# Layer-0 edge stage of a two-layer graph network: column halves and quarters on TensorE, small work moved off GpSimd

### What is the reference?

```python
def _tp(x0, x1, y0, y1, w000, w011, w101, w110):
    out0 = (einsum('eu,ev,uvw->ew', x0, y0, w000) + INV_SQRT3 * einsum('euk,evk,uvw->ew', x1, y1, w110)) / sqrt(fan0)
    out1 = (einsum('eu,evk,uvw->ewk', x0, y1, w011) + einsum('euk,ev,uvw->ewk', x1, y0, w101)) / sqrt(fan1)
    return (out0, out1)
...
xj0, xj1 = _split(node_features[col])             # 64 scalars, 32 vectors of 3
m0, m1 = _tp(xj0, xj1, e0, e1, wm000, wm011, wm101, wm110)
d0, d1 = _lin(xj0, xj1, lm0, lm1)
agg = segment_sum(_merge(m0 + d0, m1 + d1), row, num_segments=N)
a0, a1 = _split(agg)
x0, x1 = _split(node_features)
u0, u1 = _tp(x0, x1, a0, a1, wu000, wu011, wu101, wu110)
ud0, ud1 = _lin(x0, x1, lu0, lu1)
return node_features + _merge(u0 + ud0, u1 + ud1)
```

### What was edited?

- `prep` jobs A0, A1 and X1 and all `sums` are written as two matmuls, one for each half of the output partitions (`HALVES`, `SPLIT`).
- Each group sum's three units are matmuls of 32 columns into `acc1[32k:32k+32]`, put one behind the other at one slot (`SEL_AT`).
- The order within a slot and the slots themselves change: `z` fills and transposes first, then `x1` fills, sums and the other jobs, then the contractions, with units of four slots gathered at one or two (`W_AT`, `W_SPLIT`).
- Five products of edge attributes with features go from GpSimd (5 instructions a batch) to ScalarE (20 a batch, `scale_edges`). The sum over `k` in `xsum` goes away: the message weight `msg_s` is repeated three times, and the contraction runs over 96 rows instead of 32.
- The row indices go from GpSimd (6 small instructions) to VectorE (3, at slots 21 to 23); `gap` is computed once for all edges.

```diff
+W_AT = {1: 4, 2: 3, 3: 5, 5: 9, 6: 9, 7: 9, 8: 9}
+W_SPLIT = {7: 1, 8: 1}
+SEL_AT = {0: (8, 8, 8), 4: (11, 11, 11)}
-    _at = _base + {1: 3, 2: 4, 3: 5, 5: 7, 6: 8, 7: 9, 8: 10}.get(_p, 0)
-            _at = _base + ((5, 5, 6) if _p == 0 else (10, 10, 11))[_k]
...
-SUM_AT = [4, 6, 8, 10]
-PREP_AT = [12, 16, 17, 18, 19, 20, 21, 22, 23, 24, 28, 29, 30, 31, 32, 33]
-LOW_AT = [14, 26]
+SUM_AT = [3, 7, 9, 12]
+PREP_AT = [13, 15, 16, 18, 19, 20, 21, 22, 23, 24, 26, 27, 28, 30, 32, 34]
+LOW_AT = [13, 30]
+ROW_AT = [21, 22, 23]
+SCALE_AT = 9
...
+        HALVES = (slice(0, 64), slice(64, 128))
+        SPLIT = ((0, 64), (64, P))
...
-                m = pe.matmul(bk[:, 0:W], sel_rep[:, :], stk[:, q, k, :], start=True, stop=True)
+                for c in HALVES:
+                    m = pe.matmul(bk[c, 0:W], sel_rep[:, c], stk[:, q, k, :], start=True, stop=True)
...
-                pe.matmul(bk[:, 0:W], msg_a[:, :], xeT[:, 0, :], start=True, stop=False)
-                m = pe.matmul(bk[:, 0:W], msg_s[:, :], xsumT[:, :], start=False, stop=True)
+                for c in HALVES:
+                    pe.matmul(bk[c, 0:W], msg_a[:, c], xeT[:, 0, :], start=True, stop=False)
+                for c in HALVES:
+                    m = pe.matmul(bk[c, 0:W], msg_s[:, c], xpeT[:, :], start=False, stop=True)
...
-                    m = pe.matmul(o, eq[0:P, q, t, :], accs[0:P, t, :], start=True, stop=True)
+                    for lo, hi in SPLIT:
+                        m = pe.matmul(bk[lo:hi, cols], eq[0:P, q, t, lo:hi], accs[0:P, t, :], start=True, stop=True)
...
-                row = M0 - 4 * g - (32 if k == 2 else 0)
-                m = pe.matmul(acc1[at, 0:W], sel_w[:, row:row + M0], pz[:, g % 2, k, :],
+                at, row = slice(32 * k, 32 * k + 32), M0 - 4 * g
+                m = pe.matmul(acc1[at, 0:W], sel_w[:, row:row + 32], pz[:, g % 2, k, :],
                               start=(u in OPENS), stop=(u in CLOSES))
...
+        def scale_edges(b, q):
+            for t in range(T):
+                by = [ea4[0:P, q, t, k:k + 1] for k in range(4)]
+                for k in range(3):
+                    act.activation(xe[0:P, t, 1 + k, 0:64], xd[0:P, t, 0:M0], ACT.Copy, scale=by[k])
+                act.activation(xe[0:P, t, 0, 0:64], xd[0:P, t, 0:M0], ACT.Copy, scale=by[3])
+                m = act.activation(xe[0:P, t, 1:4, 64:96], xd[0:P, t, M0:D].rearrange("p (u k) -> p k u", k=3), ACT.Copy, scale=by[3])
+            m.then_inc(scaled, 1)
```

More of the change, by code:

```diff
@@ L75 @@
     _p, _base = _j % 9, _j - _j % 9
-    _at = _base + {1: 3, 2: 4, 3: 5, 5: 7, 6: 8, 7: 9, 8: 10}.get(_p, 0)
     if _s[0] == "x0":
-        UNITS += [(_at, 0, _j, "w", _s[1] + _h, "x0", _x0 % RX0, _h) for _h in range(2)]
+        UNITS += [(_base + W_AT[_p] + _h * W_SPLIT.get(_p, 0), 0, _j, "w", _s[1] + _h, "x0", _x0 % RX0, _h) for _h in range(2)]
         X0_RING[_j] = _x0 % RX0
@@ L81 @@
     elif _s[0] == "x1":
-        UNITS += [(_at, 0, _j, "w", 4 * GROUPS + _s[1 + _h][0], "x1", _x1 % RX1, _h) for _h in range(2)]
+        UNITS += [(_base + W_AT[_p] + _h * W_SPLIT.get(_p, 0), 0, _j, "w", 4 * GROUPS + _s[1 + _h][0], "x1", _x1 % RX1, _h)
+                  for _h in range(2)]
         X1_RING[_j] = _x1 % RX1
@@ L92 @@
 LAST_UNIT = {u[2]: n for n, u in enumerate(UNITS)}
[L93 to L96, removed]
+WALK = [sorted([(0, n) for n, u in enumerate(UNITS) if u[0] - NSLOT == _j] + [(1, n) for n, u in enumerate(UNITS) if u[0] == _j],
+               key=lambda w: (UNITS[w[1]][1], w)) for _j in range(NSLOT)]
+assert max(u[0] for u in UNITS) < 2 * NSLOT
+COLUMN, _c = {}, 0
+for _, _n in [w for part in WALK for w in part]:
+    _c = 1 - _c if UNITS[_n][3] == "w" else _c
+    COLUMN[_n] = _c if UNITS[_n][3] == "w" else UNITS[_n][5]
 W_UNITS = [n for n, u in enumerate(UNITS) if u[3] == "w"]
 SEL_UNITS = [n for n, u in enumerate(UNITS) if u[3] == "sel"]
-OPENS = {next(n for n in part if COLUMN[n] == c) for part in (W_UNITS, SEL_UNITS) for c in range(2)}
-CLOSES = {max(n for n in part if COLUMN[n] == c) for part in (W_UNITS, SEL_UNITS) for c in range(2)}
-J_X0, J_STK, J_XE, J_S, J_A0, J_A1, J_X1 = 0, 1, 4, 8, 9, 10, 13
+OPENS = {next(n for n in part if COLUMN[n] == c) for part in (W_UNITS, SEL_UNITS) for c in {COLUMN[n] for n in part}}
+CLOSES = {max(n for n in part if COLUMN[n] == c) for part in (W_UNITS, SEL_UNITS) for c in {COLUMN[n] for n in part}}
+J_X0, J_STK, J_XE, J_S, J_X1, J_A0, J_A1 = 0, 1, 4, 8, 9, 12, 13
 NPREP = 16
@@ L105 @@
 NJOB = NPREP + NSUM
-SUM_AT = [4, 6, 8, 10]
-PREP_AT = [12, 16, 17, 18, 19, 20, 21, 22, 23, 24, 28, 29, 30, 31, 32, 33]
-LOW_AT = [14, 26]
+SUM_AT = [3, 7, 9, 12]
[3 more added lines that the diff above has]
+SCALE_AT = 9
 X0_OUT = 7
 UPD_PARTS = 20
+assert SUM_AT[-1] < PREP_AT[0] and max(u[0] for u in UNITS) - NSLOT < UNITS[0][0]
 PASSED = []
@@ L164, in layer0_edges @@
     msg_a = sb("msg_a", [128, 128])
-    msg_s = sb("msg_s", [M1, 128])
+    msg_s = sb("msg_s", [V3, 128])
     msg_k = sb("msg_k", [128, 128])
@@ L190, in layer0_edges @@
     one = sb("one", [128, 1])
-    later = sb("later", [128, T])
     junk = sb("junk", [128, P])
-    gap = sb("gap", [128, T])
+    gap = sb("gap", [128, RE])
     move = sb("move", [128, T])
-    rowf = sb("rowf", [128, T])
     row = sb("row", [128, 2, T], I32)
     xeT = sb("xeT", [128, 4, W])
-    xsumT = sb("xsumT", [M1, W])
+    xpeT = sb("xpeT", [V3, W])
     stk = sb("stk", [V3, 2, 3, W], BF16)
@@ L271, in layer0_edges @@
     casts = sem("casts")
-    row_steps = sem("row_steps")
+    scaled = sem("scaled")
+    dup_made = sem("dup_made")
+    rows_made = sem("rows_made")
     cnt_ready = sem("cnt_ready")
@@ L388, in main @@
             if more2:
-                hold(sp, op_steps, b * 10 + 10)
+                hold(sp, op_steps, b * 3 + 3)
+                hold(sp, scaled, b + 1)
                 load(b + 2, q)
@@ L467, in split_rest @@
                                ALU.subtract).then_inc(op_steps, 1)
[L470 to L493, removed]
+        def edge_products(b, q):
+            hold(pool, op_steps, b * 3 + 2)
+            pool.tensor_tensor(xpe[0:P], xd[0:P, :, M0:D].rearrange("p t (u k) -> p t k u", k=3),
+                               ea4[0:P, q, :, 0:3].unsqueeze(3).to_broadcast([P, T, 3, M1]), ALU.mult).then_inc(op_steps, 1)
@@ L495, in duplicates @@
         def duplicates(b, q):
             hold(pool, eq_ready, b + 1)
+            hold(pool, cnt_ready, b * T + T)
             pool.tensor_tensor(dup[0:P, :, :], eq[0:P, q, :, :], lower[0:P, :].unsqueeze(1).to_broadcast([P, T, P]),
[L498 to L514, removed]
@@ L516, in scatter @@
+                               ALU.mult).then_inc(dup_made, 1)
         def scatter(b, q, t):
@@ L518, in scatter @@
                 pool.wait_ge(zeroed, n_zeroed)
-                hold(pool, row_steps, b * 7 + 8)
+                hold(pool, rows_made, b * 3 + 6)
                 hold(pool, job_done, sum_no(b, 3) + 1)
@@ L544, in main @@
                     split_rest(n, r)
[L545 to L549, removed]
+                    edge_products(n, r)
                 if g == 3:
                     duplicates(b, q)
[L552 to L558, removed]
+                if more2 and g == 4:
+                    hold(pool, ld[q], loaded(b + 2, q))
+                    hold(pool, op_steps, b * 3 + 6)
+                    hold(pool, casts, b * 4 + 8)
+                    hold(pool, scaled, b + 2)
+                    hold(pool, job_ready, job_no(b + 1, J_X0) + 1)
                 if before and g >= 4:
@@ L580, in _ @@
         pool.wait_ge(consts, 5)
-        pool.sem_inc(row_steps, 1)
+        pool.sem_inc(dup_made, 1)
+        pool.sem_inc(rows_made, 3)
+        pool.sem_inc(cnt_ready, T)
         pool.sem_inc(osum_free, 1)
@@ L587, in _ @@
         split_rest(0, 0)
[L588 to L591, removed]
+        edge_products(0, 0)
         hold(pool, ld[1], loaded(1, 1))
         hold(pool, casts, 4)
-        hold(pool, op_steps, 10)
+        hold(pool, op_steps, 3)
+        hold(pool, scaled, 1)
         hold(pool, job_ready, job_no(0, J_X0) + 1)
@@ L627, in prep @@
             elif J_STK <= j < J_STK + 3:
-                hold(pe, op_steps, b * 10 + 2)
+                hold(pe, op_steps, b * 3 + 2)
                 m = turn(bk, lambda t: parts[0:P, t, j - J_STK, :, :].rearrange("p a u -> p (a u)"), V3, identb, True)
             elif J_XE <= j < J_XE + 4:
-                hold(pe, op_steps, b * 10 + 10)
+                hold(pe, scaled, b + 1)
                 hold(pe, casts, b * 4 + 4)
@@ L634, in prep @@
             elif j == J_S:
-                m = turn(bk, lambda t: xsum[0:P, t, :], M1, ident)
+                hold(pe, op_steps, b * 3 + 3)
+                m = turn(bk, lambda t: xpe[0:P, t, :, :].rearrange("p k u -> p (k u)"), V3, ident)
             elif J_X1 <= j < J_X1 + 3:
@@ L638, in prep @@
                 hold(pe, job_done, job_no(b, J_STK + 2) + 1)
```

(95 more changed lines are left out.)

7 lines of the change are left out of this document (3 added, 4 removed).

### What does the profiler show before the change?

How to read it: one execution, slowest core, us unless ns; L and a number is a source line. 1 busy time by engine, 2 the same in 40 slices (tenths; PEclk the granted TensorE clock), 3 DMA queues, 4 the chain that set the end, 5 groups by cost and what they waited for, 6 DMA issues and landing times. The chain is left out here.

```text
span 5265.0 us, 94511 instructions
## 1 busy us (share of the span) xinstructions
PE 4903.9 (93%) x23998; PEld 2399.2 (46%) x23998; DVE 4101.4 (78%) x5976; ACT 1827.8 (35%) x4258; POOL 3785.4 (72%) x3465
## 2 busy tenths in 40 slices
PE   2899999999999999999999999997997999997887
PEld 0333333333333333333333333334775767665665
DVE  2778888888888888888888888885885666664887
ACT  1222222222222222222222222222664444443666
POOL 3578888888888888888888888872003888885666
PEclk9999999999999999999999999998998999998999
DMA  5956666666666666666666666665994666665997
GB/s 140 295 133 156 149 149 150 151 151 149 153 149 148 144 154 149 149 151 151 150 151 152 149 149 144 153 145 158 289 286 110 109 104 105 109 104 108 247 249 212
DMA packets 600883, 836.44 MB, mean 159 GB/s; under 512 B 233378, under 2 KB 525930, under 8 KB 600808
## 3 DMA queue, kind: packets, MB, share of 16 engines
q1 hardware_dynamic: 378920, 748.25, 55.7%
q0 software_dynamic: 214400, 84.80, 11.6%
q10 hardware_dynamic: 7488, 2.51, 0.2%
HBM read 656.26 MB, written 177.06 MB: 158 GB/s over the span
## 5 line engine op out<-in xcount | busy, mean ns | idle before, releaser
L534 POOL TENSOR_TENSOR pz<-pz 128x500 f32<-128x500 f32 x1200 | 1469.4, 1256 | 396.0 <-DVE pz L788 348.3
L700 PE MATMUL acc<-px,w_dir 128*64 128x500 f32 x5600 | 1501.9, 599 | 1.2 <-DVE px L805 1.2
L788 DVE TENSOR_TENSOR pz<-ring,a1T 128x1500 f32<-128x1500 f32 x400 | 686.6, 1716 | 374.5 <-PE acc L708 289.2
L805 DVE TENSOR_TENSOR px<-sx,a0P 128x1000 f32<-128x1000 f32 x800 | 947.3, 1184 | 22.6 <-DMA sx<-x_rows 21.0
L708 PE MATMUL acc<-pz,sel_w 128*64 128x500 f32 x2400 | 830.3, 592 | 15.7 <-POOL pz L534 15.4
L805 DVE TENSOR_TENSOR px<-ring,a1T 128x1000 f32<-128x1000 f32 x600 | 714.4, 1191 | 82.0 <-PE ring L687 82.0
L788 DVE TENSOR_TENSOR pz<-ring,x1T 128x1500 f32<-128x1500 f32 x400 | 683.2, 1708 | 0.0
L1503 POOL DMA_INDIRECT xg<-x,idst x200 | 255.4, 1277 | 452.4 <-DMA ef<-in_edge_attr_dram 359.5
L700 PEld LDWEIGHTS acc<-px,w_dir 128*64 128x64 f32 x5600 | 345.7, 135 | 443.2 <-issue 341.4
L523 POOL DMA_INDIRECT upd<-osum,row x200 | 407.5, 2038 | 157.9 <-ACT xeT L956 70.4
L1512 POOL DMA_INDIRECT agg<-osum,row x200 | 411.2, 2056 | 77.9 <-issue 55.5
(11 more groups left out here) (220 smaller groups left out, 7921.1 us busy)
## 6 DMA issues: line engine op xcount, KB each, us to landing
sx<-x_rows SPq DMA_DIRECT2D x1600, 250.0 KB, 4.7
agg<-zero SPq DMA_DIRECT2D x50, 672.0 KB
al<-agg SPq DMA_DIRECT2D x50, 672.0 KB
shT<-unit_by_tile SPq DMA_DIRECT2D x150, 187.5 KB
upd<-zero SPq DMA_DIRECT2D x20, 1400.0 KB
xn<-in_x_dram SPq DMA_DIRECT2D x50, 560.0 KB
un<-upd SPq DMA_DIRECT2D x50, 560.0 KB
x<-x1n SPq DMA_DIRECT2D x50, 560.0 KB
```

The source lines that it names most:

```text
L534: pool.tensor_tensor(p[:, k, :], p[:, k, :], p[:, 3 + k, :], ALU.add).then_inc(pool_done, 1)
L700: m = pe.matmul(acc0[at, 0:W], w_dir[:, n, :], (px0 if of == "x0" else px1)[:, i, h, :], start=(u in OPENS), stop=(u in CLOSES))
L788: dve.tensor_tensor(p[:, 3 * i:3 * i + 3, :], of[:, i, 0:W].unsqueeze(1).to_broadcast([128, 3, W]), by[:, q, :, :], ALU.mult).then_inc(op_ ...
L805: dve.tensor_tensor(to, of, by, ALU.mult).then_inc(op_done, 1)
```

### How long did it take before?

| what | value |
| --- | --- |
| time, median of 3 | 5261.62 us |
| the profiled execution | 5266.99 us |
| its span | 5265.0 us |
| busy in the span: TensorE, VectorE, GpSimd, ScalarE | 4903.9, 4101.4, 3785.4, 1827.8 us |
| `px<-sx` multiplies from 1000 to 3400 us | 557, at 16 a batch 34.8 batches, 68.9 us each |
| TensorE granted clock from 1000 to 3142 us, as a share of full speed | 1.00 |
| VectorE in that stretch, mean of one: `z` halves, `x0`, `x1` | 1717 and 1708, 1184, 1191 ns |
| GpSimd in that stretch, one addition of a group sum | 1254 ns |

### What did the forecast say?

The prediction took layer 0's edge loop of 50 batches to be bound by TensorE, until VectorE limits. Savings summed to 8 us, TensorE about 61; with waiting 63 us a batch, 5.9 less, times 50 is 295: 4970 us, range 4880 to 5100.

### Did it help?

New time over old: 0.9648, so faster.

The changed kernel takes 5082.39 us (median of 4 runs, 5070.88 to 5087.27), against 5264.65 us before: ratio 0.9648, 95% interval 0.9636 to 0.966, 182 us less.

What follows compares the result with a forecast made beforehand.

Steps and rivals of the forecast that it cites:

- The quarters run side by side: Group sums in layer 0's edge loop: with three 32-column units side by side, the lone third (0.98 us) should ride along.
- A change between full width and halves, put at 0.1 us: TensorE, edge loop: nine transposes beside the z fills save such changes, some 0.1 us each, about 1.5 us a batch.
- The quarters save 6.6 us of TensorE's time a batch: Group sums: two of eight thirds already pair, so 6 x 0.95 + 2 x 0.45 = 6.6 us a batch saved.
- The small matmuls of the sums may cost 1 us: Sums on TensorE: twice as many small matmuls and weight loads may cost 1 us a batch back.
- 0.6 and 0.3 for the jobs, less 1: Jobs as halves on TensorE: five matmuls save 0.6 us, three short ones about 0.3; the sums may cost 1 back.
- TensorE 61, VectorE 59.4, and some waiting, so 63 us a batch: Edge loop: TensorE needs about 61 us, VectorE 59 plus some 0.4; two nearly level engines, two buffers: 63 us a batch.
- The small work is off the path: Edge loop: work leaving GpSimd and the 20 small scalings a batch that ScalarE takes over do not affect the time.
- The strongest way to slower: Group sums: if quarters do not overlap, 24 units cost 23.5 us, not 14.5, a batch: 5640 us; chance of slower 0.05.

### Why the prediction came out as it did

The prediction was 4970 us with a range of 4880 to 5100; measured were 5082 us. The time lies inside the range, near its upper end. Direction and bottleneck were right, and the gain was 182 us instead of 295.

**The main cause.** The loop over 50 batches was bound by TensorE, 99% busy, and the change took work from it: its busy time fell from 68.2 to 60.5 us a batch, and a batch went from 68.9 to 65.2 us. Two fifths to a half of the gain are the quarters: with the halved jobs and the new slots, but without the quarters and with the small work on GpSimd, the kernel took 0.9901 of the time before, with the quarters added 0.9756 (76 us less), and with the small work moved too 0.9648 (another 57 us). Taking the quarters alone out of the full change cost 94 us, taking the halves of the jobs alone out 55 us. The first 1.0%, about 52 us, is the halved jobs and the order of the batch together with four GpSimd instructions that fell away (the additions for `xsum`, two index instructions); these were not separated.

**The quarters run side by side: right.** Three quarters hold the array for 0.97 us, as long as the third unit of a group, which mostly ran alone, did before. A change between full width and halves, put at 0.1 us, fits the trace before: a pair of units held the array for 0.94 us when a full-width fill came next (2003.44 to 2004.38) and 0.84 us when a half-width one did (2012.26 to 2013.10). The Trainium skill, page "TensorEngine Tiling (Array Packing)", section "Key Properties", says that tiles work independently and that a change of the tiling mode drains the engine. The first agrees with the 0.97 us, the second with the 0.1 us.

**The quarters save 6.6 us of TensorE's time a batch: mis-sized.** Without them TensorE's busy time in the changed kernel was 64.5 us instead of 60.5, so 4.0; in the old order they saved 4.1 (68.2 to 64.2, with ScalarE's copy put ahead). A group with a lone third cost 1.77 us without and 0.97 with them, 0.80 less instead of the 0.95 counted. The rest is probably in part the clock: the granted clock was 1.00 of full speed without the quarters and 0.97 with them, so up to an estimated 2 us a batch (3%) of TensorE's busy time was lost to half clock. This was not tested.

**The small matmuls of the sums may cost 1 us: wrong sign.** Two of the four sums took 1.04 us of the array from start to next start before (2024.12 to 2025.16), and 0.59 to 0.71 in halves. With all jobs at full width TensorE needed 2.3 us a batch more, where the prediction's terms (0.6 and 0.3 for the jobs, less 1) came to nothing. So TensorE's total came out right partly by luck: the quarters gave 2.6 us less than counted, the jobs some 2.4 more.

**TensorE 61, VectorE 59.4, and some waiting, so 63 us a batch: this is the step that failed, by its last term.** TensorE's 60.5 and VectorE's 60.1 came as forecast within 1 us (the three instructions for the row indices last 1.6 us on VectorE and not 0.4: 0.65, 0.15 and 0.81). But the waiting is nearly 5 us and not 2. The prediction took it for the friction of two level engines with two buffers. The trace shows mostly one place instead, at the start of a batch. ScalarE and GpSimd, each in order, stand there for the gathered rows of the next batch and the landed scatter of the last; TensorE stands behind ScalarE's copy and VectorE behind the group sums, 4.8 us a batch. How much such a wait can weigh was shown where the quarters were put alone into the old order: TensorE had less work ahead of that place (the quarters are faster, and the first group's pair stands behind it), stood there for 5.1 us with VectorE's next input queued behind it, fell to half clock, and the kernel took 5390 us, 2.3% more than before. One exchange on ScalarE, the copy ahead of the wait for the gather, took it to 5183 us. In the full change the same exchange gains only 31 us, moving GpSimd's wait for the scatter 18 us, and both 43 us: with both, TensorE's wait moves from the second sum to the third, since the next copy stands behind the wait for the same gather. What would free the rest is open.

**The small work is off the path: wrong.** Put back on GpSimd it costs 57 us; VectorE's wait for the group sums grows from 4.8 to 7.4 us a batch. GpSimd was busy only 82% of the time before, but VectorE gets its buffers back through it: TensorE can contract a group only when GpSimd has added it.

**The strongest way to slower, quarters that do not overlap, 5640 us:** it did not happen. That there was another way to slower, through a wait that TensorE reaches too early, the prediction did not see: with the quarters alone in the old order the kernel took 5390 us.

### What carries over to other kernels?

When the busiest engine gets work taken away, ask what it will reach too early: a wait that was hidden behind its load can cost more than the load did, above all if the next engine's input is queued behind that wait. So the order of each in-order engine around slow arrivals (a copy that frees a buffer ahead of a wait for a gather, not behind it) belongs to the change, and a part of a change tried alone in the old order may show the wrong sign. With the second engine within 15% of the first, price the place where they will meet from the waits in the trace, not as a general allowance.

### What did the hardware show that was not expected?

TensorE's granted clock fell to 0.50 (1.2 GHz) after it had stood idle for 2.7 us in the changed kernel, and in the course of a stand of 5.1 us in the kernel before with the quarters alone; there the same `z` fill took 1.20 us instead of 0.72. In the changed kernel with ScalarE's copy ahead of the wait for the gather, and in the one without the quarters, it read 1.00 over the whole stretch.

A cast of 4 numbers a partition on VectorE took 0.15 us (median) but at times 4.62 us, and then ended with GpSimd's additions. The timeline of VectorE and GpSimd in the changed kernel:

```profile
2010.78 0.65 DVE L800 SCALAR_TENSOR_TENSOR move<-cnt,gap 125x4 f32<-125x4 f32 x1
...
2015.79 4.62 DVE L809 CAST row<-row_all 125x4 int32 x1
...
2007.73 3.69 POOL L512 TENSOR_TENSOR pz<-pz 128x500 f32<-128x500 f32 x3 [4.36 <-DVE pz L777]
...
2015.46 1.22 POOL L465 DMA_INDIRECT xd<-in_x_dram,idst  x1 [0.30 <-issue]
2016.70 3.67 POOL L512 TENSOR_TENSOR pz<-pz 128x500 f32<-128x500 f32 x3
```

The cast ends at 2020.41, the additions at 2020.37. The Trainium skill, page "SBUF — State Buffer", section "Who interferes with whom", says that VectorE's casts can need a port pair that they share with GpSimd, and that whoever comes second is blocked until the first is done. The trace fits that: the gather's issue on GpSimd, under way when the cast began, ended at 2016.68. But the cast did not end then; it lasted through three additions in a row, which all began after it. The first of the three small instructions (L800) also ends with an addition, at 2011.43 and 2011.42, and takes 0.65 us in the loop against 0.16 us at the start of the kernel. So more than a microsecond of the 1.6 us that the row indices last on VectorE is an estimated stand beside GpSimd (0.65 and 0.81 us in the mean, less 0.16 and 0.15).
